# Moving the bias addition of one output tile ahead of its FFN sum, in a fused attention and FFN kernel

## What was changed

`LATE_BIAS` goes from 4 to 3. So for tile 3 GpSimd's `add_bias` waits for the normalised tile and no longer for `out_ready`, VectorE's `add_ffn` waits for the bias (`y_bias_ready`), and the store waits for `out_ready` and no longer for the bias. In GpSimd's list `add_bias(0)` moves one step up, ahead of `x_root(7)`. The order of the lists is otherwise as before: `add_bias(3)` stands right behind `add_bias(2)`, which waits for the FFN sum of tile 2.

```diff
-    LATE_BIAS = TPB
+    LATE_BIAS = TPB - 1
...
             x_root(6)
             centre_ctx(1, 3)
+            add_bias(0)
             x_root(7)
-            add_bias(0)
             centre_ctx(1, 4)
             centre_ctx(1, 5)
             add_bias(1)
```

## What the kernel has to compute

```python
def fake_quant(x, scale, zp):
    q = clip(round(x / scale + zp), 0, 255)
    return (q - zp) * scale

# x: (2, 512, 1024), ctx: (2, 1024, 1024), weight: (1024, 1024), bias: (1024,), all float32
att = matmul(fake_quant(layernorm(x), s1, z1), fake_quant(ctx, s2, z2))
x = x + tanh(g_xattn[0]) * att
ffn = einsum('bsi,oi->bso', layernorm(x), weight * weight_scale) + bias
out = x + tanh(g_ffn[0]) * ffn
```

## The kernel as it stood

| What | Value |
|---|---|
| Median of 3 runs | 112.85 us (112.39 to 113.02) |
| The profiled execution's own time | 113.02 us |
| Its span, first to last instruction | 111.2 us |
| TensorE busy | 104.6 us (94%) |
| VectorE busy | 79.9 us (72%) |
| GpSimd busy | 56.2 us (51%) |
| ScalarE busy | 53.1 us (48%) |
| Granted TensorE clock, mean of the span | 1.000 |
| First bias addition, GpSimd | starts at 52.92, 2.36 us |
| Quantisation of x tile 7, ScalarE | starts at 55.07, 1.23 us |
| Transpositions of x tiles 4 to 7, TensorE | start at 58.59, 1.06 us |
| Weight checks of VectorE (L561) | 1.21 us at 81.30, 3.36 us at 89.28 |

### One profiled run, no edit

The page is one execution under the profiler, slowest core; times in us unless marked ns, Lnnn a source line. Parts: engine busy times, 40 slices in busy tenths (PEclk is TensorE's granted clock), DMA queues, the critical chain, the costliest instruction groups (busy, mean ns, idle before and its releaser), DMA issues.

```text
span 111.2 us, 1751 instructions
## 1 busy us (share of the span) xinstructions
PE 104.6 (94%) x658; PEld 59.4 (53%) x658; DVE 79.9 (72%) x132; ACT 53.1 (48%) x50; POOL 56.2 (51%) x69
## 2 busy tenths in 40 slices
PE   2997979999899999999999999999999999999990
PEld 2997855444456446446446444464464464544660
DVE  0635759658999889793535628889979999999221
ACT  4004698979594781999997000425443030030000
POOL 3233544821675105988999990222079999100000
PEclk9999999999999999999999999999999999999999
DMA  3899999999999999600042244000000310040441
GB/s 98 206 314 421 423 407 412 407 414 405 411 411 407 411 405 407 261 21 3 0 189 87 108 189 189 0 0 3 0 0 6 133 56 0 0 189 0 189 147 50
DMA packets 6489, 21.62 MB, mean 194 GB/s; under 512 B 848, under 2 KB 1104, under 8 KB 6480
## 3 DMA queue, kind: packets, MB, share of 16 engines
q1 hardware_dynamic: 6336, 21.50, 49.8%
q10 hardware_dynamic: 144, 0.00, 0.1%
HBM read 17.31 MB, written 4.19 MB: 193 GB/s over the span
## 4 chain that ended last, share of the span: by engine, by line
PE 78%; DMA 9%; DVE 5%; SPq 2%; issue 2%; POOL 2%; ACT 1%; DVEq 0%
PE spare_bank L733 25%; PE ffn_bank L733 19%; DMA y<-x 9%; PE att_bank L716 6%; PE yT_bank L716 5%; PE yT_bank L707 5%; PE ffn_bank L716 5%; PE ffn_bank L778 5%; PE spare_bank L716 3%; PE yT_bank L778 2%; PE att_bank L707 2%; DVE x_stats L465 1%; DVE y L504 1%; PE att_bank L698 1%; SPq L212 1%
## 5 line engine op out<-in xcount | busy, mean ns | idle before, releaser
L316 POOL TENSOR_TENSOR y<-y,bias_g 128x1024 f32<-128x1024 f32 x8 | 21.7, 2724 | 0.2 <-DVE y L537 0.2
L383 ACT ACTIVATE ctx_u<-ctx_raw,par,inv 128x1024 uint8<-128x1024 f32 x15 | 18.3, 1236 | 1.8 <-DMA ctx_raw<-ctx_kv 1.7
L404 ACT ACTIVATE norm<-y,y_beta,y_alpha 128x1024 f32<-128x1024 f32 (+1 forms) x9 | 10.2, 1146 | 15.0 <-POOL y_beta L295 12.8
L303 POOL TENSOR_SCALAR ctx_q<-ctx_u,nzero 128x1024 bf16<-128x1024 uint8 x12 | 13.4, 1125 | 6.5 <-DVE ctx_u L493 3.3
L733 PE MATMUL spare_bank<-w,n_hi 128*128 128x512 f16 x64 | 14.6, 379 | 0.0
L733 PE MATMUL spare_bank<-w,n_lo 128*128 128x512 f16 x64 | 14.6, 379 | 0.0
L561 DVE SCALAR_TENSOR_TENSOR w_differs<-w,w_raw 128x1024 uint8<-128x1024 f16 x8 | 14.2, 1788 | 0.0
L292 POOL TENSOR_TENSOR y_alpha<-y_var,neg_half 128x1 f32<-128x1 f32 x8 | 4.4, 550 | 18.7 <-DVE y_var L508 18.7
L465 DVE BATCH_NORM_STATS2 x_stats<-y 128x6 f32<-128x512 f32 x16 | 10.3, 684 | 4.8 <-DMA y<-x 4.8
L716 PE MATMUL att_bank<-ctx_q,aT 128*128 128x512 bf16 x48 | 12.1, 379 | 1.0 <-POOL ctx_q L303 1.0
L514 DVE BATCH_NORM_STATS2 y_stats<-y 128x6 f32<-128x512 f32 x16 | 10.3, 685 | 1.0
(11 more groups left out here) (79 smaller groups left out, 157.0 us busy)
## 6 DMA issues: line engine op xcount, KB each, us to landing
ctx_raw<-ctx_kv SPq DMA_DIRECT2D x16, 512.0 KB, 14.4
w_raw<-w_t SPq DMA_DIRECT2D x8, 512.0 KB, 15.3
y<-x SPq DMA_DIRECT2D x7, 512.0 KB, 15.5
out<-y SPq DMA_DIRECT2D x7, 512.0 KB, 2.6
y<-x SPq DMA_DIRECT2D x2, 256.0 KB, 3.0
bias_g<-bias SPq DMA_DIRECT2D x1, 512.0 KB, 16.8
out<-y SPq DMA_DIRECT2D x1, 256.0 KB, 2.0
out<-y SPq DMA_DIRECT2D x2, 128.0 KB, 1.9
```

Of the source, the lines that this page charges most:

```text
L303: nc.gpsimd.tensor_scalar(ctx_q[:, k, :], ctx_u8[:, k, :], nzero2[:, :], 1.0, ALU.add, ALU.mult).then_inc(ctx_q_pool, 1)
L316: nc.gpsimd.tensor_tensor(y[:, t, :], y[:, t, :], bias_g[:, :], ALU.add).then_inc(y_bias_ready, 1)
L383: nc.scalar.activation(ctx_u8[:, k, :], ctx_raw[:, k, :], ACT.Identity, bias=zero2, scale=inv2[:, :]).then_inc(ctx_u8_ready, 1)
L404: nc.scalar.activation(norm[:, t % 2, cols], y[:, t, cols], ACT.Identity, bias=y_beta[:, t:t + 1], scale=y_alpha[:, t:t + 1]).then_inc(nor ...
```

## A guess before measuring

TensorE was taken to bound the kernel. Its two stalls were not to add up: the end moves by 0.15 to 0.5 us, likeliest 113.1 us, 0.25 us above before, with a range of 112.7 to 113.7.

## On the chip

Slower: a run takes 0.52% more time than it did.

| | Before | After |
|---|---|---|
| Median | 112.77 us (22 runs, 111.99 to 114.47) | 113.25 us (22 runs, 112.66 to 114.88) |
| Ratio to before, 95% interval | | 1.0052, 1.0028 to 1.0078 |
| Span of the profiled execution | 111.2 us | 111.0 us |
| Start of the first attention matmul of tile 4 | 62.94 us | 62.09 us |
| Start of the first matmul of the last FFN tile | 100.97 us | 100.54 us |

The kernel became slower by half a per cent, 0.3 to 0.9 us. A few disturbed runs are left out of the ratio. The profiled span after is not longer than before, so spans can't be compared here: the profiled execution after had tile 4's attention 0.85 us earlier. This offset is already there at the first transposition of a normalised tile (28.97 us after, 29.83 before), long before anything that the change moves. The distance on TensorE between two fixed points does not hold the offset.

The account below looks back on a forecast made before the run.

Parts of the forecast that it names:

- TensorE bounds the kernel: Whole kernel: TensorE is busy 94% of the span, and the change takes away no wait on its path, so no gain.
- The root of x tile 7: GpSimd's root made about 2.4 us later by the swap; ScalarE quantises near 55.4 instead of 55.07, at no cost.
- The attention sum of tile 4 comes 1.3 us late: VectorE's sum, begun at 66.60 before, starts 1.3 us later; TensorE stalls 0.1 to 0.2 us waiting for the normalised tile.
- The lag shrinks to 0.9 us: VectorE's 0.19 us idle per tile cuts the lag to 0.9 us by tile 6; GpSimd's late additions start near 83.5.
- VectorE comes out of the stretch beside GpSimd's late bias additions 0.2 to 0.9 us late: VectorE, slowed beside GpSimd's late bias additions with weight checks up to 3.36 us, ends 0.2 to 0.9 us late.
- a slack of 0.42 us: Low half of tile 7 ended at 100.55 before, and TensorE wants it at 100.97 for its last FFN tile.
- The end moves by the later wait: End of the kernel: it moves by 0.15 to 0.5 us, and not by the sum of the two stalls.
- Within half a per cent: Outcome within 0.5% of the time before: chance 0.65, against 0.30 for slower and 0.05 for faster.

## Review

### Why the prediction was right

**The main cause.** With the bias addition of tile 3 put ahead of its FFN sum, that sum waits on VectorE for GpSimd, which first has to add the bias of tile 2. The sum starts 3.45 us later than before (65.74 in a timeline that runs 0.85 us ahead, against 63.14). TensorE does not need it soon; what it holds up is the attention sum of tile 4 behind it on VectorE, by 1.19 us. This lag goes through the statistics to GpSimd, whose last four bias additions start 0.70 us late, back to VectorE's weight checks beside them, and to the low half of tile 7, which before ended 0.42 us ahead of the matmul that needs it (99.34 + 1.21 = 100.55, against 100.97). TensorE's last FFN tile comes 0.42 us late, and the kernel takes 113.25 instead of 112.77 us (ratio 1.0052, 1.0028 to 1.0078). With GpSimd adding the bias of tile 3 ahead of that of tile 2, the attention sum of tile 4 was on time again and the 0.42 us were gone (38.03 us on TensorE from the start of tile 4's attention to the last FFN tile, as before, against 38.45). That kernel took 113.02 us (ratio 1.0014, 0.9975 to 1.0054), which by itself would not tell the two apart; the distance does.

**TensorE bounds the kernel, and the change takes no wait from it.** Right. From tile 4's attention on TensorE lost time at two places only: 0.18 us at the transposition of tile 4 and 0.24 us at the last FFN tile.

**The root of x tile 7, behind the first bias addition instead of ahead of it, can be 2.4 us later at no cost.** Right. ScalarE started to quantise that tile at 54.45 in the profile after, 55.30 with the 0.85 added, against 55.07 before (the forecast was 55.4), long ahead of its transposition at 58.6. With the swap taken back and the bias of tile 3 left early, the kernel took 113.34 us, and TensorE's distance from tile 4's attention to the last FFN tile was 38.50 us, against 38.45 with the swap: the loss is all there without it.

**The attention sum of tile 4 comes 1.3 us late and TensorE stalls 0.1 to 0.2 us at the transposition of tile 4.** Right: 1.19 us, and a stall of 0.18 us.

**The lag shrinks to 0.9 us and goes to the late bias additions of GpSimd.** Right in kind, too large in size. The forecast took the 0.19 us of idle time that the trace before shows ahead of VectorE's attention sums of tiles 5 and 6 as what it can catch up for each tile. Measured, the lags were 1.19, 0.91 and 0.62 us at tiles 4, 5 and 6: a tile takes VectorE 3.17 us from start to start when nothing holds it (66.94 to 70.11) and TensorE 3.45, so it catches up 0.28. The idle time that the trace shows was thus less than the room to catch up. The lag then rose again, to 0.73 us at the low half of tile 4 (76.56 + 0.85 against 76.68). This half waits for ScalarE's high half (75.53 + 0.99 = 76.52), which stands behind the normalisation of tile 5, and this one carried tile 5's lag of 0.90 us (74.39 + 0.85 against 74.34). GpSimd was then 0.70 us late, not 0.9: the forecast had left out both this second path and the larger catching up, and they partly cancel.

**VectorE comes out of the stretch beside GpSimd's late bias additions 0.2 to 0.9 us late, and TensorE's last FFN tile has a slack of 0.42 us.** The range held the lag, 0.69 us. Its middle was not argued, and the runs show what fixes it: VectorE takes over the whole of GpSimd's lag. In the kernel before, with one more GpSimd instruction of 1.01 us ahead of the last four bias additions and nothing else changed, VectorE was on time going in and 1.00 us late coming out, and the kernel took 113.66 us (ratio 1.0078, 1.0040 to 1.0115). The weight checks read two tiles in SBUF (the weight and its float16 copy), and take 1.21 us with GpSimd idle. Beside the bias additions they take 1.70 to 3.36 us and end about 1.1 us behind the end of one of those. In the kernel before, the first addition ends at 82.61 + 2.35 = 84.96, and the check that began at 84.34 ends at 86.04. The durations of the four additions in the kernel before (least, median and greatest, in ns):

```profile
L316 POOL TENSOR_TENSOR y<-y,bias_g x4: 2352/3329/3339, 82.6 to 91.5; 128x1024 f32<-128x1024 f32 x4
```

The first takes 2.35 us and the others 3.33 each, 0.98 more, which fits one check running within each of them: the two take turns. The page "SBUF — State Buffer" of the Trainium skill, section "Who interferes with whom", says that a VectorE instruction with two SBUF inputs contends with a GpSimd one that reads SBUF, and that one with at most one SBUF input does not, unless it runs in one of the modes that use both ports. The trace agrees: the FFN sums and low halves, which read one tile from PSUM and one from SBUF, take 1.27 and 1.22 us beside the same additions.

The slack was mis-sized, too. In both stalls TensorE's first matmul started 0.15 us after the end of what it waited for (72.45 to 72.60, and 99.18 + 1.21 = 100.39 to 100.54), so the usable slack was 0.42 - 0.15 = 0.27 us. The sum with measured terms is 0.69 - 0.27 = 0.42 us, what the distance on TensorE shows. That this lies inside the forecast 0.15 to 0.5 us is in part luck: the lag was smaller than the 0.9 that GpSimd was given, the slack smaller than 0.42, and the two misses cancel in the difference.

**The end moves by the later wait, not by the sum of the two.** Right. The 0.18 us lost at the transposition are part of the 0.42 and not on top of it, as the last FFN tile waits for a time that VectorE sets. With the low half of tile 7 put ahead of a weight check in the changed kernel, only the second wait went: 0.18 us were left on TensorE, and the kernel took 112.93 us (ratio 1.0016, 0.9982 to 1.0049).

**The time.** 113.1 us was forecast, 0.25 above the 112.85 of the three runs known then, and 113.25 was measured, 0.48 above 112.77; the ratio of 1.0052 makes it 0.59. The traces account for 0.42 us, which lies inside the interval of the ratio, 0.3 to 0.9 us; whether anything is left beside it stays open. So the likeliest time was too low by about the size of the forecast effect: its 0.25 us was a middle value, and VectorE took the whole of GpSimd's lag. "Within half a per cent" had the larger chance, and the ratio lies just beyond that bound, which its interval does not settle.

### What to carry to other kernels

When an addition moves to another engine's earlier slot, ask what that engine does just ahead of it: here the early bias was free of its data wait but queued behind the bias of another tile, and the order of the two decided between 0 and 0.42 us. Follow a lag past the stretch in which it is hidden, as an engine that catches up (VectorE, 0.17 us late at the low half of tile 5) may already have passed it to one that hands it back (GpSimd, 0.70). For changes of some tenths of a microsecond, compare the distance between two fixed instructions of the bound engine and not the spans: it was 38.03 us both before and with the bias of tile 3 ahead of that of tile 2, while single times of the kernel before went from 111.99 to 114.47 us.

### What the runs showed of the hardware that was not expected

- VectorE's weight checks and GpSimd's bias additions alternate so strictly that here a lag of GpSimd went over to VectorE one for one: 1.01 us in, 1.00 us out, and 0.70 in, 0.69 out.
- Where TensorE waited for a ScalarE or VectorE instruction, its first matmul started 0.15 us after the recorded end of that one, while VectorE started 0.04 us after GpSimd's bias addition (61.06 + 4.64 = 65.70 to 65.74). A slack of a few tenths of a microsecond against TensorE is smaller than it looks by that amount.
- Tile 4's attention starts at 61.95 to 62.98 us in the six profiled executions, a spread of 1 us and more than the whole effect studied here.
